# Token attention in 16 equal slots, head pairs in two row halves

## The diff under test

All engines now run one loop of 16 slots a batch: in slot t TensorE makes score tile t, the maxima of one pair (1024 columns, the masks first), the values of tile t - 1, and a fixed piece of one projection, transpose or merge. Pairs 0 to 11 of the next batch have their maxima in slots 4 to 15, pairs 12 to 15 in slots 0 to 3 of the next step. A head's 48 rows (49 with its shift row) start at partition 0 or 64, without zero padding, and each head has its own matmul. The score tile has one buffer instead of two; the maxima have two of twice the size. The shift rows are made and sent for eight pairs at a time. The normalisation of x moves from VectorE to ScalarE, its factors computed on GpSimd. The prologue and the end are the same steps with absent parts left out.

```diff
     PAIRS = H // 2
-    ROWS = 6 * HD
-    GROUPS = G * TC
+    PR = PAIRS // 2
+    ROWS = 3 * HD
+    SLOTS = G * TC
+    EARLY = 4
     SCALE = float(HD) ** -0.5
-    MAXIMA_AT = [(1, 1, 1), (1, 0, 1)] * 6 + [(1, 0, 1)] + [(0, 0, 0)] * 3
-    assert sum(map(sum, MAXIMA_AT)) == PAIRS * TC
-    NR = PAIRS * TC
+    ITEMS = [("v", 1, 0, (0, 1)), ("x", 2, 0, (2,)), ("x", 2, 1, (3,)), ("s", 0, 1, (4,)), ("k", 2, 0, (5,)),
+             ("q", 2, 0, (6, 7)), ("q", 2, 1, (8, 9)), ("m", -1, 0, (10, 11)), ("s", 1, 0, (12,)),
+             ("m", -1, 1, (13, 14))]
     stack_q, stack_k, od_dram, rec_dram = scratch
...
+        nmr = m.sb("nmr", [P, TC], F32)
-        kst = [m.sb(f"kst{i}", [P, 2, G, S], F16) for i in range(2)]
+        kst = [m.sb(f"kst{i}", [P, G, S], F16) for i in range(2)]
-        mx = m.sb("mx", [P, TC, H], F32)
-        shift = m.sb("shift", [H, S], F16)
+        mx = m.sb("mx", [P, TC, 2, 2, PR], F32)
+        shift = [m.sb(f"shift{c}", [2 * PR, S], F16) for c in range(2)]
-        ps_s = [m.ps(f"ps_s{i}", [P, 2, 2 * S], F32) for i in range(2)]
-        ps_m = [m.ps(f"ps_m{i}", [P, 2, S], F32) for i in range(2)]
+        ps_s = m.ps("ps_s", [P, 2, 2 * S], F32)
+        ps_m = [m.ps(f"ps_m{i}", [P, 2, TC, S], F32) for i in range(2)]
...
+        def until(eng, name, count):
+            if not fixed(count) or count > 0:
+                eng.wait_ge(s[name], count)
+        def steps(eng, step):
+            for b in range(-3, 3):
+                step(b, b % 2)
+            with eng.Fori(0, (B - 6) // 2) as i:
+                step(2 * i + 3, 1)
+                step(2 * i + 4, 0)
+            for b in range(B - 3, B + 1):
+                step(b, b % 2)
+        def pair(b, t):
+            return (b + 1, t - EARLY) if t >= EARLY else (b, t + SLOTS - EARLY)
+        def nth(kind, b, c):
+            return (b if kind in "vk" else 2 * b + c) + 1
...
+            def shift_row(b, c, par):
+                after("s_free", 2 * b + c + 1)
+                after("p2", SLOTS * (b - 2) + (c + 1) * SLOTS // 2)
                 for e in range(2):
-                    sp.dma_start(qst[par][ROWS + e:ROWS + e + 1],
-                                 shift[PAIRS * e:PAIRS * e + PAIRS, :]).then_inc(s["shiftrow"], 16)
+                    sp.dma_start(qst[par][64 * e + ROWS:64 * e + ROWS + 1, PR * c:PR * c + PR],
+                                 shift[c][PR * e:PR * e + PR, :]).then_inc(s[f"shiftrow{c}"], 16)
...
+            def step(b, par):
+                first = fixed(b) and b == -1
+                if has(b - 2):
+                    store(b - 2)
+                if first:
+                    stack(b + 1, 1, 1 - par)
+                if has(b - 1):
                     values_out(b - 1, 3)
                     gather(b - 1)
+                if has(b + 3) and not (fixed(b) and b == -3):
+                    load_x(b + 3)
+                if has(b - 1):
+                    reciprocals(b - 1)
+                if has(b):
+                    shift_row(b, 1, par)
+                if has(b - 1):
+                    spread(b - 1)
                     residual_in(b - 1)
+                if has(b):
+                    values_out(b, 0)
+                if has(b + 1) and not first:
+                    stack(b + 1, 1, 1 - par)
+                if has(b + 2):
+                    write_k(b + 2)
+                    write_q(b + 2, 0)
+                if has(b):
+                    values_out(b, 1)
+                if has(b + 2):
+                    stack(b + 2, 0, par)
+                    write_q(b + 2, 1)
+                if has(b):
+                    values_out(b, 2)
+                if has(b + 1):
+                    shift_row(b + 1, 0, 1 - par)
+                if has(b + 3) and not (fixed(b) and b == -3):
+                    load_context(b + 3)
+            steps(sp, step)
...
+            def maxima(b, j, par):
+                if j % PR == 0:
+                    pe.wait_ge(s[f"stack{j // PR}"], 16 * 12 * (b + 1))
+                until(pe, "red", PAIRS * b + j - 1)
+                if j == 0:
                     pe.wait_ge(s["hidden"], 2 * (b + 1))
-                if r % (NR // 2) == 0:
-                    pe.wait_ge(s[f"stack{2 * r // NR}"], 16 * 12 * (b + 1))
-                if later(b) or r >= 2:
-                    pe.wait_ge(s["red"], NR * b + r - 1)
-                nc.tensor.matmul(ps_m[r % 2][:], qst[par][0:ROWS, j, P * qc:P * qc + P],
-                                 kst[par][0:ROWS, :, j // 2, :], start=True, stop=False)
-                nc.tensor.matmul(ps_m[r % 2][:], ident_b[:], hide[par][:, qc, :].unsqueeze(1).broadcast_to([P, 2, S]),
-                                 start=False, stop=True).then_inc(s["p1"], 1)
-            def shift_rows(b):
-                bank(tile_shift(b))
-                pe.wait_ge(s["red"], NR * (b + 1))
+                for e in range(2):
+                    nc.tensor.matmul(ps_m[j % 2][:, e], ident_b[:], hide[par][:], start=True, stop=False)
                 for qc in range(TC):
-                    last = nc.tensor.transpose(ps_x[0:H, P * qc:P * qc + P], mx[:, qc, :], ident[:])
-                last.then_inc(s["tile_ready"], 1)
-            def merge(b, c):
-                bank(tile_merge(b, c))
-                pe.wait_ge(s["on"], b + 1)
-                product(ps_x[:], lambda a, k: on_hl[:, a, k, P * c:P * c + P],
-                        lambda a, k: w_hl["o"][:, a, k, :]).then_inc(s["tile_ready"], 1)
-            def scores(b, k, par):
-                g, kc = k // TC, k % TC
-                if k == 0:
-                    pe.wait_ge(s["shiftrow"], 32 * (b + 1))
-                if later(b) or k >= 2:
-                    pe.wait_ge(s["ex"], GROUPS * b + k - 1)
+                    for e in range(2):
+                        at = slice(64 * e, 64 * e + ROWS)
+                        last = nc.tensor.matmul(ps_m[j % 2][:, e, qc, :], qst[par][at, j, P * qc:P * qc + P],
+                                                kst[par][at, j // 2, :], start=False, stop=(qc == TC - 1))
+                last.then_inc(s["p1"], 1)
...
+            def scores(b, t, par):
+                g, kc = t // TC, t % TC
+                if t == 0:
+                    pe.wait_ge(s["hidden"], 2 * (b + 1))
+                if t % (SLOTS // 2) == 0:
+                    pe.wait_ge(s[f"shiftrow{2 * t // SLOTS}"], 32 * (b + 1))
+                until(pe, "ex", SLOTS * b + t)
                 for e in range(2):
-                    nc.tensor.matmul(ps_s[k % 2][:, e, :], kst[par][0:ROWS + 2, e, g, P * kc:P * kc + P],
-                                     qst[par][0:ROWS + 2, 2 * g:2 * g + 2, :], start=True, stop=False)
+                    at = slice(64 * e, 64 * e + ROWS + 1)
+                    nc.tensor.matmul(ps_s[:, e, :], kst[par][at, g, P * kc:P * kc + P],
+                                     qst[par][at, 2 * g:2 * g + 2, :], start=True, stop=False)
                 for e in range(2):
-                    last = nc.tensor.matmul(ps_s[k % 2][:, e, :], ident_b[:],
+                    last = nc.tensor.matmul(ps_s[:, e, :], ident_b[:],
                                             hideT[par][:, kc, :].unsqueeze(1).broadcast_to([P, 2, S]),
                                             start=False, stop=True)
                 last.then_inc(s["p2"], 1)
...
+                for t in range(SLOTS):
+                    if has(b):
+                        scores(b, t, par)
+                    mb, j = pair(b, t)
+                    if has(mb):
+                        maxima(mb, j, par if t < EARLY else 1 - par)
+                    if t == 0 and has(b - 1):
+                        values(b - 1, SLOTS - 1, 1 - par)
+                    if t > 0 and has(b):
+                        values(b, t - 1, par)
+                    for at, (kind, d, c, when) in enumerate(ITEMS):
+                        if t in when and has(b + d):
+                            if t == when[0]:
+                                free(b, at)
+                            work(kind, b + d, c, when.index(t), len(when), (par + d) % 2)
+            steps(pe, step)
...
+            def normalise(b, c):
+                act.wait_ge(s["nmr"], 2 * b + c + 1)
+                until(act, "x_ready", 2 * b)
+                nc.scalar.activation(xn[:, c, :], x_t[:, c, :], ACT.Identity, bias=nmr[:, c:c + 1],
+                                     scale=rstd[:, c:c + 1]).then_inc(s["xn"], 1)
+            def exponentials(b, t):
+                act.wait_ge(s["p2"], SLOTS * b + t + 1)
+                until(act, "pv", SLOTS * b + t - 1)
+                nc.scalar.activation(pt[t % 2][:], ps_s[:].rearrange("p e (r n) -> p (e r) n", n=S), ACT.Exp,
+                                     scale=SCALE).then_inc(s["ex"], 1)
+            def step(b, par):
+                for t in range(SLOTS):
+                    if has(b):
+                        exponentials(b, t)
+                    if t == 0 and has(b - 1):
```

(190 more changed lines are left out.)

390 lines of the change are left out of this document (98 added, 292 removed).

## The computation

```python
xn = layernorm(x)                                  # (16, 256, 512)
q = xn @ Wq.T + bq                                 # 32 heads of 16
k, v = ctx @ Wk.T + bk, ctx @ Wv.T + bv            # 8 groups of 16
s = einsum(q, k) / sqrt(16), masked (two masks)
x = x + tanh(g_xattn) * (softmax(s) @ v @ Wo.T + bo)
```

## Where the time went without the edit

| | before |
|---|---|
| median of 3 runs | 3120.3 us |
| the profiled execution's own time | 3122.17 us |
| its span in the profile | 3120.4 us |
| TensorE matmuls busy | 2549.2 us, 82% |
| VectorE busy | 2068.1 us, 66% |
| ScalarE busy | 1669.6 us, 54% |
| GpSimd busy | 1421.8 us, 46% |
| mean granted TensorE clock | 0.911 |
| token attention, matmuls of the maxima | 1615.9 to 2499.0 us |

### Its profile

One profiled execution on the slowest core, in us unless ns is written; L12 is line 12 of the kernel. 1 busy time (PEld: TensorE's weight loads), 2 busy tenths in 40 slices (PEclk: granted clock), 3 DMA queues, 4 the chain that ended last, 5 costly groups with the idle time before them and its releaser, 6 DMA issues. The chain is left out here.

```text
span 3120.4 us, 51121 instructions
## 1 busy us (share of the span) xinstructions
PE 2549.2 (82%) x15736; PEld 1055.6 (34%) x15736; DVE 2068.1 (66%) x2663; ACT 1669.6 (54%) x2418; POOL 1421.8 (46%) x1171
## 2 busy tenths in 40 slices
PE   3899999999983139999849999999999851399998
PEld 0222222222220114444424444444444310155554
DVE  3777887877861978888665455555555406688886
ACT  1577777777772458787603334343343230266665
POOL 6557666665601325555341352342433211266664
PEclk7899999999996559999969999999999975699999
DMA  3344554545532301221141333333333224122121
GB/s 120 103 143 143 154 147 142 155 136 144 143 87 100 105 28 58 64 67 61 55 131 53 116 91 113 111 107 99 111 112 106 76 70 168 55 62 63 61 67 48
DMA packets 271768, 309.88 MB, mean 99 GB/s; under 512 B 39664, under 2 KB 182704, under 8 KB 270384
## 3 DMA queue, kind: packets, MB, share of 16 engines
q1 hardware_dynamic: 271664, 308.59, 32.4%
HBM read 195.70 MB, written 95.42 MB: 93 GB/s over the span
## 5 line engine op out<-in xcount | busy, mean ns | idle before, releaser
L588 DVE TENSOR_REDUCE a_mx<-a_ps_m 128x2 f32<-128x1024 f32 x512 | 620.9, 1223 | 198.4 <-PE a_ps_m L416 196.8
L506 ACT ACTIVATE a_pt<-a_ps_s 128x512 f32<-128x512 f32 x1024 | 556.5, 598 | 226.0 <-PE a_ps_s L430 222.9
L2283 DVE TENSOR_REDUCE c_mx<-c_ps_m 128x2 f32<-128x512 f32 x512 | 345.7, 689 | 222.6 <-PE c_ps_m L2031 214.9
L2186 ACT ACTIVATE c_pt<-c_ps_s 128x1024 f32<-128x1024 f32 x256 | 261.9, 1023 | 350.1 <-PE c_ps_s L2058 350.0
L430 PE MATMUL a_ps_s<-a_qst,a_kst 49*128 49x512 f16 x1024 | 267.5, 396 | 58.1 <-DMA a_qst<-a_shift 39.8
L2410 POOL TENSOR_TENSOR c_ob<-c_ob,c_rb 128x1024 f32<-128x1024 f32 x16 | 37.6, 2350 | 576.4 <-DMA c_rb<-c_recip 542.1
L440 PE MATMUL a_ps_o<-a_pt,a_vt 128*32 128x512 f32 x2048 | 281.0, 621 | 1.0 <-ACT a_od L492 0.6
L416 PE MATMUL a_ps_m<-a_kst,a_qst 48*128 48x512 f16 x1024 | 239.1, 398 | 8.3 <-DVE a_mx L588 8.2
L2029 PE MATMUL c_ps_m<-c_kst,c_qst 96*128 96x512 f16 x512 | 200.1, 391 | 39.8 <-DVE c_mx L2283 38.3
L1662 POOL TENSOR_TENSOR fint_it<-fint_g,fint_v 128x512 f32<-128x512 f32 x128 | 163.0, 1274 | 141.9 <-ACT fint_g L1503 106.1
L1282 POOL TENSOR_TENSOR fmx_it<-fmx_it,fmx_inv 128x2560 f32<-128x2560 f32 (+2 forms) x35 | 144.7, 4135 | 174.2 <-DVE fmx_inv L1220 174.2
(11 more groups left out here) (221 smaller groups left out, 4951.7 us busy)
## 6 DMA issues: line engine op xcount, KB each, us to landing
a_values<-a_od SPq DMA_DIRECT2D x64, 256.0 KB, 2.6
c_values<-c_od SPq DMA_DIRECT2D x64, 256.0 KB, 3.1
a_qst<-a_stack_q SPq DMA_DIRECT2D x192, 64.0 KB, 2.7
a_kst<-a_stack_k SPq DMA_DIRECT2D x192, 64.0 KB, 2.8
c_qst<-c_stack_q SPq DMA_DIRECT2D x192, 64.0 KB, 2.1
a_x_t<-x SPq DMA_DIRECT2D x16, 512.0 KB, 5.4
a_c_t<-ctx SPq DMA_DIRECT2D x16, 512.0 KB, 4.5
a_swp_q<-a_raw_q SPq DMA_DIRECT2D x64, 128.0 KB, 2.1
```

The source lines that it names most:

```text
L506: nc.scalar.activation(pt[k % 2][:, 2 * pr + e, :], ps_s[e][:], ACT.Exp, scale=SCALE).then_inc(s["ex"], 1)
L588: nc.vector.reduce_max(mx[:, qc, c, :, j % PR], ps_m[r % 2][:], axis=AX.X).then_inc(s["red"], 1)
L2186: nc.scalar.activation(pt[k % 2][:], ps_s[k % 2][:].rearrange("p e (r n) -> p (e r) n", n=S), ACT.Exp, scale=SCALE).then_inc(s["ex"], 1)
L2283: nc.vector.reduce_max(mx[:, qc, j:j + PAIRS + 1:PAIRS], ps_m[r % 2][:], axis=AX.X).then_inc(s["red"], 1)
```

## On the chip

The edit saved 2.9% of the run time.

The changed kernel takes 3028.5 us (median of four runs, 3021.6 to 3035.6) against 3122.1 us before (also four runs); the ratio is 0.9705, with a 95% interval of 0.9675 to 0.9735. By the ratio that is 92 us less. The profiled execution took 3033.4 us, with a span of 3031.7 us and a mean granted clock of 0.916.

The account below looks back on a forecast made before the run. TensorE was taken to bound the steady token attention. A step of 56.6 us less 6.3, less 2.5, plus 1.8 gives 49.6 us; 7.0 us over 15.5 steps is 108 us, so 3012 us, between 2982 and 3058.

Parts of the forecast that it names:

- main term: Token attention on TensorE: score and maxima products in two row halves save about 6.3 us a step of matmul time.
- The halves: Score and maxima products of 48 or 49 rows in row halves: 3.4 plus 2.4 to 3.4, about 6.3 us a step.
- a pair costs 0.22 us instead of 0.43: Token attention's 512-column head pairs on TensorE, priced from first attention's half layout; 16 score pairs save 3.4 us a step.
- The even slots: Breaking up the 24-matmul query projection and cutting TensorE's waits for VectorE takes back 2.5 us a step.
- new waits: Token attention steps: the single score banks' loop and the in-order queue together cost 1.8 us a step.
- The single score tile: Scores, exponential and hand-overs loop in about 2.0 us, under a 3.0 us slot, binding only in slots without a projection.
- The in-order queue: Merge and first shift row sit behind it with a few us of margin; charged within the 1.8 us a step.
- Start and end "unchanged": The stage's start and end were taken to keep their time; only 15.5 steps gain, 108 us in all.

## Review

### Why the prediction came out near, with its main term wrong

The forecast was 3012 us within 2982 to 3058, and 3028.5 us was measured. The direction, the range and the place were right: TensorE sets the pace of the token attention, and its step fell. The forecast took 7.0 us off a step of 56.6; 4.4 came off. The main cause of the measured gain is not the one it put first: 70 of the 92 us came with the 16-slot kernel even without halves, mostly as waits of TensorE that are gone.

- **The halves, forecast at 6.3 us a step, bring about 2.0 us in a step without waits.** This is the step that failed. With full rows put back into the 16 slots a step took 53.1 us; with halves and early shift rows it took 51.1 us (in the changed kernel itself, with its late shift rows, 52.2 us). The forecast took "a pair costs 0.22 us instead of 0.43" from the first attention, where a half-height pair is followed by another half-height pair. The row behind it told the other half: there the second pair starts at 505.01 us and the full-height matmul behind it at 505.33, that is 0.32 us. In the token attention every pair stands next to full-height mask products. A score pair therefore costs 0.32 us instead of 0.43, and the maxima of a pair of heads, masks included, 0.85 us instead of 0.95 with full rows in the same slot. In fifteen of sixteen slots a projection, transpose or merge stands ahead of the score pair, and the change into halves behind it takes 0.09 us back. Together that is 0.11 us a slot (3.59 against 3.70 us with half a merge). With the half-height matmuls put next to each other, and the shift rows early, the step without a wait fell to 49.45 us.
- **The even slots and what came with them are the main cause: 70 of the 92 us.** The forecast took back 2.5 us and charged 1.8 for new waits, 0.7 net. The 16-slot kernel with full rows measured a ratio of 0.9775 and a step of 53.1 us, 3.5 us less than before. Before, matmuls waited 18.3 us for VectorE's maxima, 9.5 us for the normalised values and 6.0 us for exponentials in 600 us, 3.2 us a step; in that kernel 2.8 us in all. This run keeps the 1024-column maxima, the normalisation on ScalarE, the shift rows sent for eight pairs at a time and the quicker copies on GpSimd, and which of these was needed was not tried.
- **One line of the change, which the forecast did not price, may be a part of these 70 us.** GpSimd's copy of the normalised values to float16 is now written with two multiplications by 1.0 instead of one and takes 1.05 us instead of 2.77. Before, it stood on the way to the merge that TensorE waited for:

```profile
2247.43 2.77 POOL L2369 TENSOR_SCALAR c_on_hl<-c_ob 128x1024 f16<-128x1024 f32 x1 [0.20 <-POOL c_ob L2410]
2252.55 2.75 PE L1981 MATMUL c_ps_x<-c_w_o,c_on_hl 128*128 128x512 f16 x12 [1.36 <-POOL c_on_hl L2372]
```

  The 1.72 us saved are as long as or longer than all but one of the eight waits that make up the 9.5 us. Taking 1.72 us off each of the fourteen such waits of the whole stage, or all of a shorter one, gives at most 19 us through the merges, an estimate from the trace of before. No run has this line alone.
- **The single score tile, charged as a loop of about 2.0 us: right in size, and harmless in steady steps.** Where no maxima are left, in the last step, the slots are 2.04 us long and TensorE waits 0.55 us in each. In full slots of 2.19 us and more it hardly shows.
- **The in-order queue, charged at 1.8 us together with the loop: 1.3 us, nearly all for shift rows and for the values' bank.** Issued 0.5 to 0.6 us behind the copy that makes it, instead of 5.6 to 8.2 us behind, the first shift row was waited for no more: steps of 51.1 us and a ratio of 0.9652, against 52.2 us and 0.9705. So this part of the shortfall is shown in the waits and the steps; the intervals of the two ratios just overlap.
- **Start and end "unchanged": they gave 14.5 us**, 11.5 of it ahead of the first scores, where projections and maxima of the first batches now interleave. At the end, 1.7 of the 3.0 us are the shorter GpSimd copy ahead of the last merge. The last two steps gave 13.8 us, 7.4 of them in the very last, where a merge waited 14.1 us for GpSimd before and waits 4.6 us now. These gains kept the time near the forecast although its steady step was off by 2.6 us. The forecast had no term for them, so that part of its nearness is luck.
- **The halves without the slots bring nothing.** In the old order of groups, with one score tile, they took 1.0086 of the time before; group by group they stood between 0.11 us quicker and 0.07 us slower, and the single tile and longer waits made the difference.

The Trainium skill's page "TensorE: Matmul & The Clock Gate", in the section "The mechanism", states that TensorE pulls a weight load ahead of matmuls in flight when its row group does not conflict with theirs or when it goes to the background weight buffer, and, in a list below, that a weight load overlaps with matmuls in flight only when the row group differs. The trace agrees with the list where heights change: in the changed kernel the weight loads of the half-height maxima start with their matmul, behind 0.42 us of idle time, while a full-height load behind a full-height matmul starts 0.22 us ahead of its own (2007.82 against 2008.04 us). Full-height matmuls share all rows, so among them the list's rule does not hold here and the measurement decides; it fits the first sentence, with its background buffer.

```profile
2007.59 0.11 PEld L2057 LDWEIGHTS c_ps_s<-c_hideT,c_ident_b 128*128 128x128 bf16 x2 [0.23 <-issue]
2007.82 0.31 PEld L2036 LDWEIGHTS c_ps_m<-c_hide,c_ident_b 128*128 128x128 bf16 x2
2008.56 0.11 PEld L2040 LDWEIGHTS c_ps_m<-c_kst,c_qst 48*128 48x128 f16 x4 [0.42 <-issue]
```

Ahead of the values, which have the full height, the load starts with its matmul too (2044.12 us for both, with full rows in the slots), and there the change costs about 0.10 us as well. That the lost 0.10 us is such a weight load that could not run ahead is argued from these rows; no run shows it apart.

### What to carry to other kernels

Price a matmul that shares the engine with another in row halves together with its neighbours: read the start of the next matmul for each kind of neighbour it will have, and keep matmuls of one height next to each other. When TensorE is 95% busy, count its last waits by releaser before anything else; here they were worth more than all the half-height products. And when slots get shorter, look at what the in-order queue issues just ahead of a transfer that the next step starts with, since that wait can take back what the slots gain: with slots 0.11 us shorter, the waits for shift rows grew from 9.0 to 25.7 us in 600. And when a change bundles several edits, price each line that touches an operation at the end of a wait, however small it looks.

### What the runs showed of the hardware

The same float32 to float16 copy of 128x1024 on GpSimd took 1.05 us written with two multiplications by 1.0 and 2.77 us written with one. For 128x512 it was 0.62 against 1.49 us.

VectorE's small mask operations slowed down when they met GpSimd: in the changed kernel one of 128x512 took 2.24 us, against a mean of 0.43 us before and in the kernel with the early shift rows. The Trainium skill's page "SBUF — State Buffer", section "SBUF: two separate sides", says that VectorE and GpSimd share one port pair: a GpSimd operation and a VectorE operation in a two-port mode, or with two inputs in SBUF, lock each other out, and the loser blocks. The rows fit: the mask operation ends 0.29 us after the GpSimd one. That it ran in such a mode is not shown.

```profile
2012.97 2.44 POOL L2290 TENSOR_TENSOR c_c_hl<-c_c_t,c_c_hl 128x1024 f16<-128x1024 f32 x1
2013.46 2.24 DVE L2195 TENSOR_SCALAR c_hide<-c_both 128x512 bf16<-128x512 f32 x1
```

A wait costs more than its length. After 3.37 us of idle time in the changed kernel, six merge matmuls took 2.00 us from start to start, where they take 1.40 us otherwise:

```profile
2405.14 2.06 PE L1972 MATMUL c_ps_x<-c_w_o,c_on_hl 128*128 128x512 f16 x6 [3.37 <-POOL c_on_hl L2290]
2407.14 0.61 PE L2054 MATMUL c_ps_s<-c_qst,c_kst 49*128 49x512 f16 x2
```

The granted clock from 2400 to 2410 us is 0.83, against 1.00 in the ten us on either side: part of that stretch ran at the lower of the two levels, 1.2 instead of 2.4 GHz.
